# Small statistics and gate steps in other forms, and the last group's additions and the zeroing placed behind the first tiles of the second attention

**Trace summary.** One profiled execution on the slowest core, in us unless ns is written; L12 is line 12 of the kernel. 1 busy time (PEld: TensorE's weight loads), 2 busy tenths in 40 slices (PEclk: granted clock), 3 DMA queues, 4 the chain that ended last, 5 costly groups with the idle time before them and its releaser, 6 DMA issues.

```text
span 1112.2 us, 28766 instructions
## 1 busy us (share of the span) xinstructions
PE 986.2 (89%) x9452; PEld 771.9 (69%) x9454; DVE 782.5 (70%) x2231; ACT 697.4 (63%) x2113; POOL 734.7 (66%) x1068
## 2 busy tenths in 40 slices
PE   4999999999999887989999799888898749899995
PEld 2555555555555447989999477767677639899995
DVE  3688888898888955634455768899999966444554
ACT  3477877878778664546556456676667635455553
POOL 8654567767667136766566757688899746756664
PEclk8699999999999988999999789999999979999998
DMA  9999983000000024567874999991000027566884
GB/s 337 407 405 405 395 243 114 15 9 14 17 14 14 9 93 135 156 208 215 251 208 132 360 407 406 408 344 27 13 16 20 20 90 197 165 206 207 272 241 113
DMA packets 121864, 203.13 MB, mean 183 GB/s; under 512 B 13296, under 2 KB 67240, under 8 KB 121590
## 3 DMA queue, kind: packets, MB, share of 16 engines
q1 hardware_dynamic: 111462, 184.08, 49.4%
q0 software_dynamic: 9728, 16.95, 4.4%
q10 hardware_dynamic: 528, 0.26, 0.1%
HBM read 76.72 MB, written 127.65 MB: 184 GB/s over the span
## 4 chain that ended last, share of the span: by engine, by line
PE 35%; POOL 23%; DVE 19%; issue 17%; ACT 4%; DMA 1%; POOLq 1%; DVEq 0%; SPq 0%; ACTq 0%
POOL rows_out L1072 15%; PE bank L1702 6%; PE bank L1304 6%; PE bank L1663 5%; POOL SETTLE L1071 4%; PE bank L1623 3%; DVE QK L1408 3%; DVE NMP L1884 3%; POOL rows_in L714 3%; PE bank L1644 2%; PE bank L1618 2%; PE bank L1681 2%; DVE NMP L1880 1%; DVE PT L1419 1%; PE bank L1284 1%
## 5 line engine op out<-in xcount | busy, mean ns | idle before, releaser
L1103 ACT ACTIVATE QT<-bank,B 128x128 f32<-128x128 f32 x704 | 201.4, 368 | 162.2 <-PE bank L1126 162.2
L1826 ACT ACTIVATE PT<-bank 128x512 f32<-128x512 f32 x320 | 188.2, 603 | 74.9 <-PE bank L1644 74.4
L1072 POOL DMA_INDIRECT rows_out<-Y,XI x176 | 175.2, 995 | 74.5 <-POOL SETTLE L1071 67.7
L1126 PE MATMUL bank<-XIT,PT 128*128 128x128 f32 x1408 | 194.0, 282 | 5.6 <-DVE XIT L1183 5.5
L1137 PE MATMUL bank<-W,QT 128*128 x1408 | 188.9, 278 | 1.3 <-ACT QT L1103 1.3
L1242 POOL TENSOR_TENSOR PT<-PT 128x512 f32<-128x512 f32 x128 | 158.4, 1267 | 44.8 <-ACT PT L1349 44.7
L1126 PEld LDWEIGHTS bank<-XIT,PT 128*128 128x128 f32 x1408 | 175.2, 196 | 9.1 <-DVE XIT L1183 7.7
L1137 PEld LDWEIGHTS bank<-W,QT 128*128 128x128 f32 x1408 | 173.5, 194 | 1.6 <-issue 1.6
L714 POOL DMA_INDIRECT rows_in<-XG,POS x128 | 126.6, 989 | 44.2 <-issue 34.6
L1663 PE MATMUL bank<-KT,QT 48*128 48x384 bf16 (+3 forms) x512 | 123.7, 313 | 13.3 <-DVE NMP L1880 8.3
L1188 DVE TENSOR_TENSOR YB<-bank,B2R 128x128 f32<-128x128 f32 x176 | 51.3, 291 | 109.7 <-PE bank L1137 109.2
(11 more groups left out here) (265 smaller groups left out, 2008.1 us busy)
## 6 DMA issues: line engine op xcount, KB each, us to landing
rows_in<-XI SPq DMA_DIRECT2D x32, 3120.0 KB, 30.7
PT<-in_w_dram SPq DMA_DIRECT2D x176, 256.0 KB
XI<-rows_in SPq DMA_DIRECT2D x176, 65.0 KB
PT<-rows_out SPq DMA_DIRECT2D x31, 256.0 KB, 4.0
W<-in_w2pack_dram SPq DMA_DIRECT2D x4, 1536.0 KB
rows_in<-XI SPq DMA_DIRECT2D x2, 1560.0 KB, 31.1
rows_out<-Y,XI POOLq DMA_INDIRECT x176, 3.4
X<-in_h_dram SPq DMA_DIRECT2D x8, 256.0 KB, 5.2
```

Of the source, the lines that this page charges most:

```text
L1072: pool.indirect_dma_start(out=rows_out, out_offset=bass.IndirectOffsetOnAxis(ap=XI_I[:, u, D + 1:D + 2], axis=0), in_=Y[:, u % 4, :], in_o ...
L1103: a = act.activation(HT[:, u % 2, c, :], psH[u % 2][:, c * P:(c + 1) * P], ACT.Gelu, bias=B1[:, bass.ds(e * FC + c, 1)])
L1126: mm = pe.matmul(psH[u % 2][:, c * P:(c + 1) * P], W1[:, u, c * P:(c + 1) * P], XIT[:, u % 2, :], start=True, stop=True)
L1826: act.activation(PT[:, m % PT_SLOTS, :], psB[m % 2][:, :], ACT.Exp, scale=float(D) ** -0.5).then_inc(exp_done, 1)
```

**Starting point.**

| what | value |
|---|---|
| median of 3 runs | 1116.18 us (1112.99 to 1117.37) |
| the profiled execution | 1113.9 us, its span 1112.2 us |
| busy share of the span | PE 89%, DVE 70%, POOL 66%, ACT 63% |
| chain that ended last, by engine | PE 35%, POOL 23%, DVE 19%, issue 17%, ACT 4% |

**Computes.**

```python
x = L0_attn_a_h
x = x + _L0_attn_a_ref(_layernorm(x, axis=-1), ...)   # causal attention over 512 tokens, 16 heads
x = x + _L0_ffn_ref(_layernorm(x, axis=-1), ...)      # 24 experts, the best 2 per token
x = x + _L0_attn_b_ref(_layernorm(x, axis=-1), ...)   # attention across the 16 heads of a token
x = x + _L0_ffn_ref(_layernorm(x, axis=-1), ...)      # the same experts again
```

```python
att = jnp.einsum('bthd,btgd->bthg', q, k) / jnp.sqrt(jnp.float32(Dh))
out = jnp.einsum('bthg,btgd->bthd', jax.nn.softmax(att, axis=-1), v)
```

**Patch.** Five things change.

- The number of filler matmuls behind tile 3's transpose goes from 18 to 30.
- `add_eps` uses `tensor_reduce` in place of `tensor_scalar`: the mean is negated by a maximum over one element, and the epsilon is added as a sum over two neighbours, variance and a column that GpSimd fills with the epsilon at the start (two small memsets). `MEAN` and `MEG` get two more columns.
- The sum `1 + e` (`EXP1`) goes to PSUM; the reciprocal is taken twice, once to the row's gate and once to PSUM (`FIRST_GATE`), and the second gate's product reads the latter.
- `keep_more` moves from VectorE to ScalarE, as an ACTIVATE ahead of the scaling (seven in the second attention, the last in the second expert phase).
- The four additions of the last group go from the end of the first expert phase to behind tile 0 and tile 1 of the second attention (`add_fetched` for both halves at T = 0, `add_to_tokens` for both at T = 1). The zeroing of `XI` goes, as `refill`, from the end of `experts_pool` to behind the products of tiles 0 and 1 in `attb_pool`.

```diff
-SPIN_TURNED, SPIN_QUERIES, SPIN_EXPS = 2, 2, 18
+SPIN_TURNED, SPIN_QUERIES, SPIN_EXPS = 2, 2, 30
...
+        EXP1, FIRST_GATE = choice(17 * NE + GT, GT), choice(17 * NE + 2 * GT, GT)
...
+            pool.memset(MEAN[:, :, 2:3], EPS).then_inc(f_const, 1)
+            pool.memset(MEG[:, :, 2:3], EPS).then_inc(f_const, 1)
...
-            dve.tensor_scalar(stats[:, :, 0], stats[:, :, 0], -1.0, None, ALU.mult)
-            dve.tensor_scalar(stats[:, :, 1], stats[:, :, 1], EPS, None, ALU.add).then_inc(done, 1)
+            dve.tensor_reduce(stats[:, :, 0], stats[:, :, 0:1], AX.X, ALU.max, negate=True)
+            dve.tensor_reduce(stats[:, :, 3], stats[:, :, 1:3], AX.X, ALU.add).then_inc(done, 1)
...
-                dve.tensor_scalar(EXP1[:, :], EXPD[:, :], 1.0, None, ALU.add).then_inc(r_g1, 1)
+                dve.tensor_scalar(EXP1, EXPD[:, :], 1.0, None, ALU.add).then_inc(r_g1, 1)
...
-                dve.reciprocal(XG[:, par, :, 0, D], EXP1[:, :]).then_inc(r_g2, 1)
+                dve.reciprocal(XG[:, par, :, 0, D], EXP1)
+                dve.reciprocal(FIRST_GATE, EXP1).then_inc(r_g2, 1)
...
-                dve.tensor_tensor(XG[:, par, :, 1, D], EXPD[:, :], XG[:, par, :, 0, D], ALU.mult).then_inc(r_gate, 1)
+                dve.tensor_tensor(XG[:, par, :, 1, D], EXPD[:, :], FIRST_GATE, ALU.mult).then_inc(r_gate, 1)
...
-        def keep_more(dve, n):
-
-            wait(dve, r_xadd, n)
-            dve.wait_ge(r_rstd, n + 1)
-            dve.tensor_scalar(RSG1[:, :], RSG[:, :], 1.0, None, ALU.add).then_inc(r_more, 1)
+        def keep_more(act, n):
+
+            act.wait_ge(r_rstd, n + 1)
+            act.activation(RSG1[:, :], RSG[:, :], ACT.Identity, bias=ONE[:, :]).then_inc(r_more, 1)
...
-                    if g == GROUPS - 1 or COMBINE_AT[g] + step >= ROW_TILES:
+                    if (ph, g) == (1, GROUPS - 1) or g < GROUPS - 1 and COMBINE_AT[g] + step >= ROW_TILES:
                         combine(dve, ph, g, step)
...
+                if T == 0:
+                    refill(pool)
...
+                    if g - 2 < GROUPS - 1:
+                        keep_more(act, GROUPS + g - 2)
...
-                if s % GT == 0 and routed(g - 2):
-                    keep_more(dve, GROUPS + g - 2)
...
+                if T in (0, 1):
+                    combine(dve, 0, GROUPS - 1, T)
+                    combine(dve, 0, GROUPS - 1, T + 2)
```

More of the change, by code:

```diff
@@ L139, in hybrid_layer @@
         STAT = sb("STAT", [P, GT, 6])
-        MEAN = sb("MEAN", [P, RING, 2])
+        MEAN = sb("MEAN", [P, RING, 4])
         RSD = sb("RSD", [P, RING])
@@ L143, in hybrid_layer @@
         STG = sb("STG", [P, GT, 6])
-        MEG = sb("MEG", [P, GT, 2])
+        MEG = sb("MEG", [P, GT, 4])
         RSG = sb("RSG", [P, GT])
@@ L157, in hybrid_layer @@
         EULER = sb("EULER", [P, GT])
-        EXP1 = sb("EXP1", [P, GT])
         RUNS = sb("RUNS", [P, GROUPS + 1, NE])
@@ L466, in ffn_consts_sp @@
             sp.dma_start(GB[:, :], gate_b.broadcast_to([P, NE])).then_inc(f_w_in, 16)
-            sp.wait_ge(f_const, 14)
+            sp.wait_ge(f_const, 16)
             for c in range(GROUPS // 2):
@@ L492, in group_stats @@
             if i >= 2:
-                a = dve.bn_aggr(MEAN[:, par * GT + i - 2, :], STAT[:, i - 2, :])
+                a = dve.bn_aggr(MEAN[:, par * GT + i - 2, 0:2], STAT[:, i - 2, :])
             if i == 5:
@@ L514, in add_eps @@
             dve.wait_ge(var_done, n + 1)
-            dve.tensor_scalar(stats[:, :, 0], stats[:, :, 0], -1.0, None, ALU.mult)
-            dve.tensor_scalar(stats[:, :, 1], stats[:, :, 1], EPS, None, ALU.add).then_inc(done, 1)
+            dve.tensor_reduce(stats[:, :, 0], stats[:, :, 0:1], AX.X, ALU.max, negate=True)
+            dve.tensor_reduce(stats[:, :, 3], stats[:, :, 1:3], AX.X, ALU.add).then_inc(done, 1)
         def power(pool, n, stats, rsd, shift, eps_done, power_done, done):
             pool.wait_ge(eps_done, n - GROUPS + 1)
-            pool.tensor_tensor(rsd, stats[:, :, 1], NHALF[:, :], ALU.pow).then_inc(power_done, 1)
+            pool.tensor_tensor(rsd, stats[:, :, 3], NHALF[:, :], ALU.pow).then_inc(power_done, 1)
             pool.wait_ge(power_done, n - GROUPS + 1)
@@ L546, in route_stats @@
             if i >= 2:
-                a = dve.bn_aggr(MEG[:, i - 2, :], STG[:, i - 2, :])
+                a = dve.bn_aggr(MEG[:, i - 2, 0:2], STG[:, i - 2, :])
             if i == 5:
@@ L899, in last_group_act @@
                 route_second(act, n, 1)
+            if ph == 1 and j == 1:
+                keep_more(act, n)
             if ph == 1 and 2 <= j < 2 + GT:
@@ L1079, in experts_pool, with refill @@
             over_rows(body)
[L1080 to L1083, removed]
-                pool.wait_ge(f_refill, 1)
-                pool.iota(XI_I[:, :, D + 1], pattern=[[0, STEP]], base=NOWHERE, channel_multiplier=0).then_inc(f_refill, 1)
+        def refill(pool):
+            for i in range(STEP):
+                pool.wait_ge(f_ys[i], 16 * (ROW_TILES // STEP))
+            pool.memset(XI[:, :, :], 0.0).then_inc(f_refill, 1)
+            pool.wait_ge(f_refill, 1)
+            pool.iota(XI_I[:, :, D + 1], pattern=[[0, STEP]], base=NOWHERE, channel_multiplier=0).then_inc(f_refill, 1)
         def experts_act(act, ph):
@@ L1771, in _ @@
             first_batch()
-            pe.wait_ge(f_const, 14)
+            pe.wait_ge(f_const, 16)
             pe.wait_ge(f_w_in, 32)
@@ L1972, in _ @@
             dve.wait_ge(f_w_in, 32)
-            dve.wait_ge(f_const, 14)
+            dve.wait_ge(f_const, 16)
             dve.wait_ge(b_const, 1)
```

**Effect.** Change in run time: -0.96%.

The changed kernel took 1105.55 us (median of 4 runs, 1101.58 to 1105.89) against 1116.78 us for the kernel before on the same chip (4 runs, 1112.99 to 1117.76): ratio 0.9904, 95% interval 0.988 to 0.9928. The forecast was 1102.0 us, range 1095.5 to 1110.4. On a second chip, with 12 runs of the changed kernel and 29 of the one before, the ratio was 0.9946 (0.9917 to 0.9976), 7.4 us by the medians. The profiled execution took 1105.87 us, its span is 1104.1 us, 8.1 us under that of before.

A forecast was written before the change was run, and what follows sets the result against it. In the second attention TensorE sets the pace first, VectorE later. Savings of 5.6 (entrance) and 9.0 (waits) less 0.4 elsewhere gave 14.2 us, 1099.7 from the profiled 1113.9, forecast as a median of 1102.0 us, range 1095.5 to 1110.4.

The forecast's parts named there:

- rivals (1) to (3): Entrance clock stays low, 1108.4 us (0.10); groups held at 33.7 us, 1108.0 (0.08); new forms still wait, 1107.6 (0.05).
- rival (2): Second attention: TensorE and ScalarE hold every group at 33.7 us; saving 8.2 us, time 1108.0 us; chance 0.08.
- groups of 34 to 35 us with clean forms: Sign of being wrong: groups stay that long with unheld VectorE forms, putting the pace on ScalarE or TensorE.
- Term A: Entrance of the second attention: earlier first sum and TensorE kept at full clock save 5.6 us, bounds -0.8 to 7.3.
- what it buys is the clock: Entrance: the longer filler eats 1.35 us but spares TensorE 4.38 us of idling and keeps its clock up.
- price nothing under that cover: Entrance: moved additions cost nothing, as tile 1's sum is wanted 2 us later; without that cover, at most 2.7 us.
- Term B: Grouped tiles of the second attention: taking out VectorE's waits for GpSimd saves 9.0 us, bounds 3 to 13.2.
- I take about 32 us as what the others allow: Grouped tiles: without VectorE's waits, the other engines allow groups of about 32 us.
- rival (5): TensorE doesn't come back from half clock, each such tile costing 4.1 us more; at five, 1122.5 us; chance 0.04.
- Term C: Elsewhere, mainly the first attention: added reciprocals and two small memsets cost 0.4 us, bounds 0 to 1.1.
- the gain passes through: Behind the second attention: the second expert phase starts from its end, so nothing of the gain is lost.
- Rival (3): New small forms wait for GpSimd all the same, place not form deciding; saving 8.6 us, time 1107.6 us; chance 0.05.

The follow-up runs named there:

- x10_before: The kernel before, run again unchanged for a second profile of its entrance; ratio 1.0018.
- x3_spin18: The changed kernel with 18 filler matmuls again instead of 30; 1107.94 us, ratio 0.9972 to the kernel before.
- x12_spin30: The kernel before with 30 filler matmuls in place of 18 and nothing else; 1110.73 us, ratio 1.0018.
- x1_entrance: The kernel before with only the additions and refill moved and 30 fillers, all small forms old; 1108.8 us, ratio 0.9956.
- x8_keep_dve: The changed kernel with the scale's addition back on VectorE in its old form and place; 1104.72 us, ratio 0.995 to the kernel before.
- x11_both_eps: x9_both with the statistics' reduces turned back into scalars; 1127.97 us, ratio 1.0163 to the kernel before.
- x4_norm: The changed kernel with ScalarE's four normalizations of a finished group moved ahead of the latents' copy; 1097.5 us, ratio 0.988 to the kernel before.
- x9_both: x4_norm with ScalarE's scaling of the finished group's rows also moved ahead of the third tile's latents' copy; 1092.73 us, ratio 0.9817 to the kernel before.
- x2: The kernel before with only the new small forms, its entrance and 18 fillers as before; 1112.84 us, ratio 1.0014.
- x7_hold: The changed kernel with 5 filler products on TensorE behind each finished group's transposes; 1108.25 us, ratio 0.9956 to the kernel before.
- x6_norm_old: The kernel before with additions and refill moved, 30 fillers and ScalarE's normalizations early, all small forms old; 1109.46 us, ratio 0.9963.

**Why the prediction was right, and where it was not.**

**How much was luck.** The range went up to 1110.4 us in order to take in rivals (1) to (3), so a time of 1105.55 us inside it does not tell the forecast from them. Against 14.2 us forecast, 11.2 us came by the medians on the first chip and 7.4 on the second, which is nearer to the 8.2 of rival (2). Of the prediction's own signs, the clean small forms, the first sum and VectorE's busy time came as signs of being right; but groups of 34 to 35 us with clean forms, its sign of being wrong, came as well. The halves taken apart (0.9956 for the moves, 1.0014 for the forms) put the gain with the moves, where the forecast had put 9.0 of 14.2 us with the forms.

**Term A** forecast 5.6 us; the pair of profiles shows 7.86, the other executions of the old entrance 3.5 to 4.0. The start of the first sum was right: 2.7 us earlier was expected, 8.12 - 5.36 = 2.76 came. The step "what it buys is the clock" failed twice: the long stay at half clock wasn't a property of the old order (x10_before), and the fillers don't decide it (x3_spin18, x12_spin30). The step "price nothing under that cover" for the moved additions is doubtful as well. The same new entrance ran without any half-clock sum in x1_entrance, x8_keep_dve and x11_both_eps (A 37.6 against 38.1), so its clock differs between executions too. In the chain of after the additions stand for 2.59 us ahead of tile 1's sum, and queued behind that sum on VectorE is tile 0's product with the values, for which TensorE then waits:

```profile
623.22 2.59 DVE PT L1169 x2
625.81 2.21 DVE QK L1417
...
628.79 2.21 DVE PT L1428
631.04 3.51 PE bank L1311 x16
```

The prediction had asked only when tile 1's sum is wanted, not what else is queued behind it. Additions one tile later weren't tried.

The moved refill cost nothing that shows: GpSimd's longest wait ahead of a send was 8.8 us before and 8.9 after, both for the positions.

**Term B** forecast 9.0 us, and 4.37 came in this pair (6.7 and 7.8 against the two later executions of the old groups, in each of which the group from tile 15 took 38.5 to 39.8 us, with half sums at half clock). These are not the forms' alone: x1_entrance, with the moves and the old forms, has a B as short. The removed waits were right for this pair, 15.4 us less VectorE busy time over the span (782.5 to 767.1); but the 14 long instances, 14.2 us of holding, belonged to the forecast's profile: the two later ones have 11 with 11.1 us, x1_entrance 6 with 6.3. The step that failed is "I take about 32 us as what the others allow". It subtracted VectorE's held time from stretches in which VectorE was on the chain, and so read a floor at which no one stood. The rows showed ScalarE's scaling on the chain of the shortest group; the normalizations had a like place, one tile earlier, and the prediction didn't put the two orders side by side. Rival (2) had the mechanism, a group held by ScalarE and TensorE, at 33.7 us; it came at 34.5, with a half sum at half clock in most groups, which only rival (5) had thought of there. The half clock alone doesn't make that difference: x8_keep_dve has such half sums too (3.48, 3.65 and 3.27 us) in groups of 33.7. What it has on VectorE is the addition that the forecast moved to ScalarE for 0.25 us a group. That 32 us is nearly what a group takes once ScalarE's steps are out of the way (31.8 in x4_norm and x9_both) shows that the number was right for another kernel.

**Term C**: everything ahead of the entrance was 1.63 us later in after; in five of the other kernels it was earlier than in before (key copy at 609.39 to 613.07). The forecast 0.4 us can't be told from that scatter. 1.1 us of the 1.63 come at one wait of VectorE for a row transfer near 575 us.

**The end**, for which the prediction had nothing ("the gain passes through"), took 2.5 us back. 1.6 of these stand behind the last sum, where TensorE has the same gap in both kernels. Before:

```profile
887.67 2.05 PE L1304 MATMUL bank<-PT,IDF 128*128 128x128 f32 x16 [3.00 <-DVE PT L1419]
```

and after:

```profile
877.07 3.68 PE L1311 MATMUL bank<-PT,IDF 128*128 128x128 f32 x16 [2.99 <-DVE PT L1428]
```

x10_before has the slow one too (3.41 us), so it isn't the change. What is open: E was 229.9 to 231.2 us in the three executions of the old order and 231.7 to 235.6 in the eleven others, also where only the moves or only the forms were made. In x2, x3 and x9 (E of 233.3 to 235.5) the clock in the first 90 us of the second expert phase was 0.96, against 0.98 in before and in after. But x7_hold, which has the longest E (235.6), has 0.98 there, so this clock doesn't explain it, and the cause stays open.

**Rival (3)**, that the place and not the form makes the wait, is out: x11_both_eps changes the form alone, at the same places, and costs 37 us. In six profiles, 40 of these reduces ran while one of GpSimd's products did, and none of the 40 took over 163 ns; in after it was 6 of 26, and the others met no product.

The Trainium skill (SBUF — State Buffer, Who interferes with whom) states a port pair that VectorE shares with GpSimd: forms such as tensor_scalar can contend for it, as can a form with two SBUF inputs, while tensor_reduce on this chip never does. Every run here agrees: scalars held up to 5.58 us, reduces of the same size at 152 and 161 ns under the same products. That page of the Trainium skill has the loser blocked until the other's instruction finishes. That fits 58 of the 63 held instances of these profiles; in the other five it lasted until a row of four had finished, and there the measurement decides.

The rule weighed against the change (the Trainium skill, VectorE: DVE Perf Modes, Rules for kernel authors: a tensor_reduce on a hot path is slow) is outweighed at four columns: the reduces cost 152 and 161 ns, near the 148 of the earlier trace rows.

**What to carry to other kernels.**

Before pricing removed waits, write down the chain of each other engine over one period as if the waits were gone: the floor is the longest of these, and a small ScalarE step ahead of a long one can be all that holds it. A removal that measures as nothing (here 1.0014 alone) can be worth 0.8% once that next step is moved (x4_norm against x6_norm_old), so test it there before giving it up; the 3.5% between x9_both and x11_both_eps are more than that, since the holds themselves grew to four times their length there. Count the waits to be removed in more than one execution, since how many there are depends on how the engines meet (14, 11, 11, and 6 with the moves). And take a half-clock stretch for a cost of the code only when a second execution shows it in the same place.

**What was not expected of the hardware.**

How long a held form of VectorE was held went with what GpSimd did just before. In the second attention of seven profiles (before, x10, x12, x1, x6, x8, x11) 63 instances of 128x4 forms took over 0.5 us; the other seven have none. 58 of them were held to the end of one product at most, 1.27 us the longest, though in most of them more products of the row followed; two could even follow one another, each held by a product of its own. The other five, 4.35 to 5.58 us, were held to the end of the last of four; two of them (5.49 and 5.58) began while the send ahead of the row was still running. In all five the row of products began straight behind an indirect send, with no wait (734.21 behind a send that ended at 734.18 in x11_both_eps); in none of the 58. In the profile of before each row that met a held form had waited for ScalarE first, so the long hold could not be read from it. Why a send makes this difference was not tested.

The same gap on TensorE, 2.99 and 3.00 us at one place of the program, was followed by half clock in two executions and by full clock in a third; in x4_norm alone gaps of 1.50 us at one place of the group were followed by full clock at 728 us and by half clock at 760 us. The gap alone doesn't tell which comes.
